# Side work moved behind the scans' row products, and an expert's output drained tile by tile

**Trace summary.** The page is one execution under the profiler, slowest core; times in us unless marked ns, Lnnn a source line. Parts: engine busy times, 40 slices in busy tenths (PEclk is TensorE's granted clock), DMA queues, the critical chain, the costliest instruction groups (busy, mean ns, idle before and its releaser), DMA issues.

```text
span 4275.9 us, 26856 instructions
## 1 busy us (share of the span) xinstructions
PE 3467.7 (81%) x9129; PEld 1617.1 (38%) x9240; DVE 3215.1 (75%) x2030; ACT 2017.5 (47%) x2105; POOL 3023.8 (71%) x1422
## 2 busy tenths in 40 slices
PE   5666666477998999487998997688999895899999
PEld 2222222145334334154343342363333332644443
DVE  5999999989888888989888889898888894100000
ACT  2434344354665657455655565455656553211111
POOL 3888788789888889798888898798889893000000
PEclk8777778778999999688999998798999997999999
DMA  2111111111232223112232232112222231012222
GB/s 81 54 44 50 44 44 60 50 35 57 99 102 94 94 97 104 59 40 79 97 108 82 98 114 84 45 62 80 94 99 98 94 106 36 23 52 74 74 76 72
DMA packets 79409, 316.22 MB, mean 74 GB/s; under 512 B 9245, under 2 KB 16285, under 8 KB 79273
## 3 DMA queue, kind: packets, MB, share of 16 engines
q1 hardware_dynamic: 79272, 314.51, 21.8%
HBM read 306.55 MB, written 7.93 MB: 74 GB/s over the span
## 4 chain that ended last, share of the span: by engine, by line
PE 36%; DVE 29%; ACT 16%; issue 10%; POOL 8%; DMA 0%; SPq 0%; DVEq 0%; POOLq 0%; another core or an unknown queue 0%; ACTq 0%
DVE h L1017 17%; PE ps L1521 12%; PE ps L1539 11%; ACT ps L653 6%; DVE dbu L1002 6%; POOL h L512 5%; POOL acc L533 3%; ACT L653 3%; PE ps L1253 3%; ACT hid L792 2%; PE ps L1385 2%; ACT L792 2%; PE ps L1417 2%; PE ps L1438 1%; DVE ps L1154 1%
## 5 line engine op out<-in xcount | busy, mean ns | idle before, releaser
L1017 DVE TENSOR_TENSOR_SCAN h<-ps,dbu 128x1024 f32<-128x1024 f32 x768 | 1756.5, 2287 | 198.2 <-ACT ps L653 151.9
L512 POOL TENSOR_TENSOR h<-h,cbc 128x1024 f32<-128x1024 f32 (+1 forms) x768 | 1522.1, 1987 | 441.9 <-DVE h L1017 440.0
L653 ACT ACTIVATE ps<-dt,ch 128x1024 f32<-128x1024 f32 x768 | 858.7, 1118 | 1427.3 <-DVE h L1017 1425.3
L533 POOL TENSOR_TENSOR acc<-acc,h 128x1024 f32<-128x1024 f32 x602 | 1425.7, 2381 | 103.3 <-DVE h L1029 71.4
L1539 PE MATMUL ps<-hid,ring 128*128 128x512 f32 x2304 | 1090.6, 614 | 5.4 <-issue 2.1
L1521 PE MATMUL ps<-xln,ring 128*128 128x512 f32 x2304 | 1044.8, 597 | 27.3 <-ACT dt L643 17.7
L1002 DVE TENSOR_TENSOR dbu<-dtu,ps 128x1536 f32<-128x1536 f32 (+2 forms) x576 | 898.4, 1560 | 118.8 <-PE ps L1350 107.6
L1539 PEld LDWEIGHTS ps<-hid,ring 128*128 128x128 f32 x2304 | 450.8, 197 | 544.1 <-issue 520.2
L1521 PEld LDWEIGHTS ps<-xln,ring 128*128 128x128 f32 x2304 | 438.9, 192 | 549.5 <-issue 517.1
L792 ACT ACTIVATE hid<-ps,b_sb 128x512 f32<-128x512 f32 x384 | 254.5, 685 | 447.0 <-PE ps L1521 445.2
L1385 PE MATMUL ps<-h,ident 128*128 128x512 f32 x512 | 351.9, 828 | 102.2 <-POOL h L512 102.2
(11 more groups left out here) (135 smaller groups left out, 2132.3 us busy)
## 6 DMA issues: line engine op xcount, KB each, us to landing
ring<-in_wpk SPq DMA_DIRECT2D x192, 768.0 KB, 4.2
cbc<-c_rows SPq DMA_DIRECT2D x256, 512.0 KB, 3.7
spare<-in_x SPq DMA_DIRECT2D x7, 1536.0 KB, 8.3
out<-x SPq DMA_DIRECT2D x4, 1536.0 KB, 7.5
ring<-qk_rows SPq DMA_DIRECT2D x4, 576.0 KB, 5.9
ring<-in_wqkv SPq DMA_DIRECT2D x4, 576.0 KB, 6.9
tmp<-in_gmat SPq DMA_DIRECT2D x4, 448.0 KB, 3.4
u<-in_x SPq DMA_DIRECT2D x1, 1536.0 KB, 8.1
```

The source lines that it names most:

```text
L512: pool.tensor_tensor(h[:, j, first:], h[:, j, first:], cbc[:, n % 2, first:], ALU.mult).then_inc(hc_done, 1)
L533: pool.tensor_tensor(acc[:, j, :], so_far[:, j, :], h[:, j, :], ALU.add).then_inc(acc_done, count)
L653: act.activation(banks(DA, 2), dt[:, k % 2, j, :], ACT.Exp, scale=nega[:, j, n + k * N:n + k * N + 1]).then_inc(da_done, 1)
L1017: dve.tensor_tensor_scan(rev(h[:, j, :], k), rev(banks(DA, 2), k), rev(dbu[:, n % 2, j, :], k), 0.0, ALU.mult, ALU.add).then_inc(scan_done, 1)
```

**Starting point.**

| | us |
|---|---|
| time, median of 3 executions | 4279.69 (4276.63 to 4279.96) |
| the profiled execution's own time | 4277.73 |
| its span in the trace | 4275.9 |
| TensorE matmul busy over the span | 3467.7 (81%) |
| VectorE busy | 3215.1 (75%) |
| GpSimd busy | 3023.8 (71%) |
| ScalarE busy | 2017.5 (47%) |

**Task.**

```
# scan layer, per direction k and state n (h over the 1024 places)
h = h * exp(dt * A[n]) + (dt * u) * B[n]
y += h * C[n]
...
# experts, all four computed for every token, weighted by the masked gate
h = gelu(einsum('bsd,edh->ebsh', x, w1) + b1)
y = einsum('ebsh,ehd->ebsd', h, w2) + b2
out = einsum('bse,ebsd->bsd', masked, y)
```

**Patch.** In a slot of VectorE, `side(0)` moves from ahead of the first input product to behind it, and `side(1)` from behind the second scan to behind the output product, directly ahead of the third scan. `expert_out` scales and adds one tile of 512 places at a time, the third tile first, and `y_scale` and `y_read` count tiles, not outputs. TensorE's gate row waits for the first drained tile alone, its first product into each other bank for that bank's tile, and ScalarE's copy of the gate row waits until all three scales of the output before are done.

```diff
--- before.py
+++ after.py
@@ -220,6 +220,7 @@
         SSM_PLACES = ((0, slice(0, L), (PH, NH)), (1, slice(0, L), (PY, NH)), (2, slice(0, HALF), (PO,)),
                       (2, slice(HALF, L), None))
         E_B = NE * NH
+        DRAIN = (CT - 1,) + tuple(range(CT - 1))
         PAIRS_B = E_B * PAIRS
 
         block = ctx.enter_context(nc.Block())
@@ -394,7 +395,7 @@
                 sp.dma_start(spare[:], image(b)).then_inc(xres_full, 16)
 
             def store(b):
-                sp.wait_ge(y_read, b * E_B + (E_B + 1))
+                sp.wait_ge(y_read, (b + 1) * (E_B * CT) + 1)
                 sp.dma_start(out[bass.ds(b, 1)].rearrange("b (t p) l -> p (b t) l", p=P), x1[:]).then_inc(out_done, 16)
 
             def group_blocks():
@@ -780,6 +781,8 @@
 
             def gate_row(b, ec):
                 act.wait_ge(gbc_full, b * E_B + (ec + 1))
+                if b * E_B + ec:
+                    act.wait_ge(y_scale, (b * E_B + ec) * CT)
                 act.activation(gbc[:], banks(PY + CT - 1), ACT.Copy).then_inc(gbc_copy, 1)
 
             def activate(b, q):
@@ -1049,9 +1052,9 @@
                     shift(b + 1)
                 if after and last:
                     step_input(*after, 0)
-                side(0)
                 if not last:
                     inputs(b, k, n + 1, 0)
+                side(0)
                 scan(b, k, n, 1)
                 if after and last:
                     step_input(*after, 1)
@@ -1059,7 +1062,6 @@
                     split_first(*after)
                 if after and n == DT_N + 1:
                     split_rest(*after)
-                side(1)
                 first, new_rows = is_int(b, 0), rows_at(b, k, n)
                 if first and k == TURN and n == 0:
                     tensor_sums(True)
@@ -1068,6 +1070,7 @@
                 if first and not last:
                     inputs(b, k, n + 1, 1)
                 outputs(b, k, n)
+                side(1)
                 scan(b, k, n, 2)
                 if not last:
                     inputs(b, k, n + 1, 2 if first else 1)
@@ -1149,15 +1152,14 @@
 
                 dve.wait_ge(pair_used, g * PAIRS + (PAIRS + RING))
                 dve.wait_ge(gbc_copy, g + 1)
-                y, t = banks(PY, CT).rearrange("p (t n) -> p t n", t=CT), x1[:, :, chunk * HALF:(chunk + 1) * HALF]
-                for o in range(CT):
-                    ins = dve.scalar_tensor_tensor(out=y[:, o, :], in0=y[:, o, :], scalar=b2_sb[:, o, ec // NH:ec // NH + 1],
-                                                   in1=gbc[:], op0=ALU.add, op1=ALU.mult)
-                ins.then_inc(y_scale, 1)
-                dve.wait_ge(y_scale, g + 1)
-
-                dve.wait_ge(y_read, g + 1)
-                dve.tensor_tensor(t, t, y, ALU.add).then_inc(y_read, 1)
+                for i, o in enumerate(DRAIN):
+                    y, t = banks(PY + o), x1[:, o, chunk * HALF:(chunk + 1) * HALF]
+                    dve.scalar_tensor_tensor(out=y, in0=y, scalar=b2_sb[:, o, ec // NH:ec // NH + 1],
+                                             in1=gbc[:], op0=ALU.add, op1=ALU.mult).then_inc(y_scale, 1)
+                    dve.wait_ge(y_scale, g * CT + (i + 1))
+
+                    dve.wait_ge(y_read, g * CT + (i + 1))
+                    dve.tensor_tensor(t, t, y, ALU.add).then_inc(y_read, 1)
 
             def side(b, m, part):
 
@@ -1488,7 +1490,7 @@
                     if m == 0:
 
                         pe.wait_ge(acc_done, b * (K * N * CT) + (K * N * CT + CT))
-                        pe.wait_ge(y_read, b * E_B + 1)
+                        pe.wait_ge(y_read, b * (E_B * CT) + 1)
                         for s in range(NH):
                             norm_mean(PY, acc, s)
                     if m == 1:
@@ -1524,7 +1526,8 @@
 
             def gate_row(ec, e, chunk):
 
-                pe.wait_ge(y_read, ec + 1)
+                if ec:
+                    pe.wait_ge(y_read, (ec - 1) * CT + 2)
                 pe.matmul(banks(PY + CT - 1), ident[0:NE, e:e + 1].broadcast_to([NE, P]),
                           gt[:, chunk * HALF:(chunk + 1) * HALF], start=True, stop=True).then_inc(gbc_full, 1)
 
@@ -1535,6 +1538,8 @@
                 if p == 0 and o == CT - 1:
 
                     pe.wait_ge(gbc_copy, ec + 1)
+                elif p == 0 and ec:
+                    pe.wait_ge(y_read, (ec - 1) * CT + (o + 3))
                 for s in range(2):
                     mm = pe.matmul(banks(PY + o), w2[:, s, o * P:(o + 1) * P], hid[:, p % 2, s, :],
                                    start=(p == 0 and s == 0), stop=(p == PAIRS - 1 and s == 1))
```

**Estimate beforehand.** While scans run beside attention and experts, VectorE and GpSimd are each about 88% busy, neither alone setting the pace; the rest is waits in their chain. Order -20, drain -10 and +10, 5 given back: 4280 - 15 = 4265 us, range 4235 to 4292.

**Effect.** Slower: a run takes 0.76% more time than it did.

| | us | ratio to the kernel before |
|---|---|---|
| before, median of 6 | 4278.59 (4276.63 to 4279.96) | |
| the change, median of 6 | 4310.77 (4309.84 to 4313.39) | 1.0076, interval 1.0063 to 1.0089 |

The account below looks back on a forecast made before the run.

Parts of the forecast that it names:

- the order: Side work moved behind VectorE's products in images 1 to 3: a quarter to a third of GpSimd's 71.4 us wait goes, -20 us.
- the drain: Drain counted by tiles: gate row about 2.5 us earlier, -10 us; about 0.4 us more for each of 24 drains, +10 us.
- 5 given back: Input and output products, moved forward, wait for TensorE's rows while side work stands behind them: some 5 us lost.
- mostly slack: TensorE's waits for the input product (104.4 us) and output product (71.9 us) mostly do not count, as TensorE is not the limit.
- The way it could be slower: Products moved forward wait longer for TensorE's rows than the 5 us assumed; slower was given a chance of 0.20.
- the worse case: Products wait 1 us longer in half of 57 side slots, drains cost 10 us without gain: about 4300 us.
- The last stretch: Experts alone, TensorE busy 505.4 of 515 us: nothing expected beyond some 0.4 us at the last drain.

**Why the prediction was wrong.**

**Main cause, and what was forecast.** The prediction was 4265 us, 15 us faster, -20 for the order, 0 for the drain and 5 given back; the kernel took 4310.8 us, 32.2 slower. What made it slower is that VectorE now comes to the first input product before TensorE has spread the B row, while the side work that used to fill this time stands behind the product. Most of it is in one slot of each image, 24, where that side work is the first expert's drain: putting it back ahead of the product there, and nothing else, brought the changed kernel to 4279.7 us; leaving VectorE's order alone and spreading only that row earlier on TensorE brought it to 4288.4 us. Slot 24 was then 2.2 us longer than with the drain put back, and this is a wait for ScalarE that spreading the row early brought about itself; so the drain's place behind the product costs next to nothing there once the row has come.

**The parts, one at a time.** Moving the first piece of side work alone costs 40.8 us, moving the second alone 7.8 us, draining by tiles alone gives 18.8 us. They add up to some +30 us, against +32.2 measured for all.

**The order was forecast at -20 us, with 5 us given back; together it measured +50.6.** This is the step that failed, in sign. It took a quarter to a third of the 71.4 us that GpSimd's sums wait for the output product as time that an earlier product would save. With the second piece of side work moved alone these waits fell to 17.7 us, by far more than that, and the kernel took 7.8 us more: GpSimd's products waited 497.8 us for scans in place of 440.0. In the whole change it was 16.3 us for the sums and 526.9 us for the products. The total wait at GpSimd did not fall, as its products follow the scans, and VectorE's scans came later. GpSimd at 88% busy was no proof that its waits set the pace. TensorE's waits, which the prediction called mostly slack, did not pay either: its two largest for VectorE's products fell by 48 us together, while others grew, from 379 to 395 us in all.

**The way it could be slower was named, and mis-sized and misplaced.** The prediction took 5 us for products that wait longer for rows, and for the worse case 1 us in half of the 57 slots with side work. (That case adds up to 4280 + 28.5 + 10 = 4318 us; the 4300 us that it gave leave in most of the order's gain, of which it said that little would be on the path.) Moving the first piece alone measured 40.8 us. The slots were not alike. It depends on what TensorE has ahead of the row: in slot 24 those are 16 expert matmuls, the last 12 of them 5.31 us, VectorE waited 3.00 us for the row, then TensorE waited 3.24 us for the drain to free a bank, and VectorE 3.84 us for the next row. One wait of 3 us made the slot 7.4 us longer, and some 4.8 us of this came with TensorE's clock, a term that the prediction did not have: behind its wait the granted clock was 0.51 (0.74 at this place before), and the 18 matmuls around the C row took 14.9 us in place of 10.1. Slots 1 and 3 of an image, where the layer norm's centring moved behind the product, lengthened too, in image 2 by 3.95 and 2.72 us, of which the first piece's move alone gave 2.39 and 0.97; what made up the rest is open.

**The drain was forecast at -10 and +10, so zero; it measured -18.8.** The cost was right in size: 0.40 us for each drain's slot, as three scale-and-add pairs in place of three scales and an add. That the gate row starts about 2.5 us earlier was right as well (1.53 us from the first scale in place of 3.92, so 2.39). What was too small is how much of this reaches the end: the row for the output product, which had been 2.03 us late behind the gate row, came in time, and slots behind drains became up to 3.5 us shorter. TensorE's granted clock over that stretch was 0.81 in place of 0.61, and the share of the clock in the gain is open.

**Most of the second move's cost was not foreseen in kind.** Behind the output product, the side work (in slots 2 and 17) meets the sums that this product has just released on GpSimd. Three small VectorE instructions that took 0.68, 0.92 and 0.30 us took 2.50, 1.97 and 2.32 us, 4.9 us an image, 14.7 in three. The Trainium skill ("SBUF — State Buffer", "Who interferes with whom" and "Summary: rules for kernel authors") says that a VectorE instruction with two SBUF inputs and a GpSimd one that reads SBUF contend for a shared read interface, and the one that comes second waits for the whole of the other. The trace agrees: x1 plus the residual, both in SBUF, began at 859.99 us, 0.40 us after a sum of GpSimd that ran until 861.93, and ended at 862.49. Slot 13, 1.9 us longer by the same move, is the late row once more: its product waited 2.79 us for the C row in place of 0.56, and the attention's maximum of 1.22 us, which had filled that time, came behind it. Other slots gave part of all this back, hence 7.8 us net.

**The last stretch** was forecast within 0.4 us of before. With experts alone TensorE was busy 504.47 of 515.00 us in the change and 505.43 of 515.00 before. From the first scan of the last slot to the end there were 721.4 us in the change, 720.3 before and 720.7 to 722.3 in the other kernels, so a difference of 0.4 us cannot be told here.

**What to carry to other kernels.**

On an engine that works in order, work that waits for nothing is worth most directly ahead of an instruction that waits for another engine; before moving it behind, look in the trace slot by slot at when the awaited row is written and what the writer has ahead of it, as one slot in 64 can carry the whole result. A wait of a nearly full engine is a gain only if what that engine waits for next comes earlier too. Counting a drain by tiles can pay even at 0.4 us more for each drain, where another engine needs only the first tile to go on: here it gave 18.8 us.

**What the runs showed of the hardware.**

The same work of TensorE ran at two clocks. In slot 24 of the change the granted clock was 1.00 (2.4 GHz) until TensorE had waited 3.24 us for the drain, and then 0.51, near the lower level of 1.2 GHz, up to the C row and beyond. Windows of the change, around that wait (length, then TensorE, its weight loads, VectorE, ScalarE, GpSimd, granted clock, DMA share and GB/s; counts in brackets):

```profile
1174.32:1182.80 8.48, 5.25 (x13) 2.00 (x11) 5.44 (x5) 5.35 (x6) 7.39 (x4) 1.00 0.46 162
1182.80:1194.00 11.20, 11.19 (x13) 3.65 (x14) 7.29 (x8) 3.91 (x5) 2.16 (x2) 0.51 0.00 1
```

The stretch from the gate row to the C row of the kernel before, then, in the kernel that spreads slot 24's B row early, the stretch ahead of the gate row, which follows a wait of TensorE of 1.85 us, and the one behind it:

```profile
1166.89:1173.41 6.52, 6.52 (x10) 2.13 (x10) 5.02 (x3) 4.66 (x5) 3.44 (x3) 0.74 0.11 41
...
1169.68:1176.86 7.18, 7.18 (x17) 3.05 (x17) 7.11 (x7) 1.97 (x2) 7.10 (x4) 1.00 0.45 161
1176.90:1183.50 6.60, 6.60 (x16) 2.56 (x16) 4.21 (x5) 5.60 (x6) 1.27 (x2) 1.00 0.08 32
```

From the gate row to the C row it was 9.24 us at the low clock and 4.88 us at the full one, for the same ten matmuls and no wait of TensorE in between: 4.4 us, more than the 3.24 us of the wait ahead of it. In the kernel before, with a wait of 0.85 us at that place, the granted clock was 0.74 and the same took 6.52 us. So what followed a short stall of TensorE cost more here than the stall itself. A wait alone does not tell it: the 1.85 us in the kernel with that row spread early were followed by a clock of 1.00, the 0.85 us before by 0.74, and what makes the clock fall was not isolated.

Image 0 has no side work, and its slots are in the same order in every kernel; yet between the first scans of images 0 and 1 there were 757.3 us in the trace of the change and 753.7 us before. A kernel with the same code for it as the change (slot 24's side work put back) took 754.2 us. In all kernels here it was 753.7 to 757.3 us. So some 3 us of the 35.5 us between the two spans may not be the change's; where they come from is open.
